# Reordering the first products, transposes and loads of a routed two-layer kernel

## The edit

On TensorE, first_product(0) and high_product(0) stand ahead of the transposes of groups 1 and 2, high_product(1) behind last_product(0), and two of twelve warm-up transposes are gone. Group 1's x^T is copied by VectorE instead of ScalarE. ScalarE issues the load of w_in ahead of that of the indices. On SyncE's queue b_last goes behind x of group 2, wo_early of experts 0 and 1 ahead of gb0 and bo, and w_first of group 4 ahead of the 2 MB wo. On GpSimd group 2's bias adds go behind group 0's inverse deviations. The waits on xT_copied and mid_passed are renumbered to match.

```diff
             load_x(1)
-            sp.dma_start(flat(b_last[:, 0:3, :]), row(rows0, 0, 3 * H)).then_inc(b_last_loaded, 16)
             sp.dma_start(flat(w_mid[:]), w0[:, 7 * H:9 * H]).then_inc(w_mid_loaded, 16)
             load_x(2)
+            sp.dma_start(flat(b_last[:, 0:3, :]), row(rows0, 0, 3 * H)).then_inc(b_last_loaded, 16)
...
             load_x(3)
+            load_wo_early(0, ex)
             sp.dma_start(flat(gb0_row[:]), row(rows0, 3 * H, 2 * H)).then_inc(gb0_loaded, 16)
             sp.dma_start(flat(bo_row[:]), row(rows1, 0, E * H)).then_inc(bo_loaded, 16)
-            load_wo_early(0, ex)
...
             load_w_hid(4, 2)
+            load_w_first(4)
             sp.dma_start(wo_sb[:], wo).then_inc(wo_loaded, 16)
             load_w_hid(6, 2)
-            load_w_first(4)
...
             add_last_bias(0)
             add_last_bias(1)
-            add_last_bias(2)
             invert_deviation0_of_pair(0)
             invert_deviation0_of_pair(1)
+            add_last_bias(2)
...
             pe.wait_ge(ident_made, 1)
-            keep_warm(12)
+            keep_warm(10)
             transpose_x0(0)
             pe.wait_ge(idx_ready, 1)
             c0, br0 = load_branches(0)
             transpose_x0(1)
             c1, br1 = load_branches(1)
-            transpose_x(1)
             pe.wait_ge(w_in_loaded, 16)
             first_product(0)
             high_product(0)
-            first_product(1)
-            transpose_x(2, range(0, 2))
+            transpose_x(1)
+            transpose_x(2)
             pe.wait_ge(w_mid_loaded, 16)
             mid_product(0, c0)
-            transpose_x(2, range(2, 4), after_mid=True)
-            high_product(1)
+            first_product(1, after_mid=True)
             pe.wait_ge(w_last_loaded, 16)
             pe.wait_ge(zeroed, ZEROED)
             last_product(0, br0)
+            high_product(1)
             first_product(2)
...
+            act.dma_start(flat(w_in[:, 0:3, :]), w0[:, 0:3 * H]).then_inc(w_in_loaded, 16)
             act.dma_start(flat(raw_idx[:]), indices.rearrange("(a b) n -> a (b n)", a=1)).then_inc(idx_loaded, 16)
-            act.dma_start(flat(w_in[:, 0:3, :]), w0[:, 0:3 * H]).then_inc(w_in_loaded, 16)
...
             copy_xT0(0)
             copy_xT0(1)
-            copy_xT(1)
...
             copy_w_first(2)
+            copy_xT(1)
             copy_xT(2)
```

More of the change, by code:

```diff
@@ L370, in transpose_x, with first_product @@
                     mm.then_inc(xT_done, 2)
-            def first_product(n):
-                if n in (2, 3):
-                    pe.wait_ge(xT_copied_by_dve, n - 1)
+            def first_product(n, after_mid=False):
+                if n in (1, 2, 3):
+                    pe.wait_ge(xT_copied_by_dve, n)
                 elif n > 0:
-                    pe.wait_ge(xT_copied, 4 if n == 1 else 2 * n - 2)
+                    pe.wait_ge(xT_copied, 2 * n - 4)
                 if n >= 3:
@@ L384, in first_product @@
                     mm = nc.tensor.matmul(at_lo[n][:, j, :], w_first[:, n % 3, j, :], xT[:, n % 2, j, :], start=True, stop=True)
+                    if after_mid and j == 0:
+                        mm.then_inc(mid_passed, 1)
                 mm.then_inc(first_done, 1)
@@ L537, in _ @@
             last_product(3, br3)
-            pe.wait_ge(xT_copied, 6)
+            pe.wait_ge(xT_copied, 4)
             transpose_n(2)
@@ L553, in _ @@
                     if n + 1 < NG:
-                        pe.wait_ge(xT_copied, 2 * n)
+                        pe.wait_ge(xT_copied, 2 * n - 2)
                     else:
@@ L715, in copy_xT @@
                 dve.wait_ge(xT_done, 2 * n + 2)
-                dve.wait_ge(hi_done, n - 1)
+                if n > 1:
+                    dve.wait_ge(hi_done, n - 1)
                 nc.vector.tensor_copy(xT[:, n % 2], at_xT[n][:]).then_inc(xT_copied_by_dve, 1)
```

## The program it belongs to

```python
# layer 0, c = branch of the sequence
out_nr  = gelu(x @ w1_nr + b1_nr) @ w2_nr + b2_nr
out_tsr = gelu(x @ w1_tsr + b1_tsr) @ w2_tsr + b2_tsr
h = gelu(x @ w1_sr + b1_sr)            # 256 features
h = gelu(h @ w2_sr + b2_sr)
out_sr = h @ w3_sr + b3_sr
y = x + where(c == 0, out_nr, where(c == 1, out_tsr, where(c == 2, out_sr, 0)))
x = layernorm(y, 1e-5) * gamma + beta
# layer 1, e = expert of the sequence
h = gelu(x @ Wi[e] + bi[e])            # 512 features
r = h @ Wo[e] + bo[e] + x
x = layernorm(r, 1e-12) * gamma[e] + beta[e]
```

## The kernel as it stood

| | before |
|---|---|
| median of 3 runs | 104.5 us (103.76 to 104.8) |
| profiled execution | 103.66 us, span 101.5 us |
| TensorE matmul busy | 93.4 us (92%) |
| VectorE busy | 69.3 us (68%) |
| ScalarE busy | 67.3 us (66%) |
| GpSimd busy | 65.2 us (64%) |
| granted TensorE clock, mean | 0.986 of full speed |

### Its profile

One profiled execution on the slowest core, in us unless ns is written; L12 is line 12 of the kernel. 1 busy time (PEld: TensorE's weight loads), 2 busy tenths in 40 slices (PEclk: granted clock), 3 DMA queues, 4 the chain that ended last, 5 costly groups with the idle time before them and its releaser, 6 DMA issues.

```text
span 101.5 us, 3211 instructions
## 1 busy us (share of the span) xinstructions
PE 93.4 (92%) x766; PEld 88.3 (87%) x766; DVE 69.3 (68%) x276; ACT 67.3 (66%) x206; POOL 65.2 (64%) x133
## 2 busy tenths in 40 slices
PE   3989999999998799999999999999999999999910
PEld 3876758999887799999999999999999999999900
DVE  2153495969362967298838955398968988849891
ACT  0645775982977479958985777949966757857500
POOL 4009966499899299819990899239915984904350
PEclk9999999999999999999999999999999999999995
DMA  2999899899999777488764341625466523030311
GB/s 60 268 297 338 263 387 322 278 386 429 414 351 278 208 177 262 134 271 279 276 192 131 89 120 43 190 94 132 124 167 195 140 85 103 0 110 0 103 52 52
DMA packets 18309, 19.78 MB, mean 195 GB/s; under 512 B 1650, under 2 KB 13170, under 8 KB 18162
## 3 DMA queue, kind: packets, MB, share of 16 engines
q1 hardware_dynamic: 17856, 19.29, 60.2%
q10 hardware_dynamic: 434, 0.27, 1.1%
HBM read 17.45 MB, written 2.10 MB: 193 GB/s over the span
## 4 chain that ended last, share of the span: by engine, by line
PE 59%; SPq 19%; DMA 10%; issue 5%; DVE 3%; POOLq 1%; POOL 1%; DVEq 0%
PE p_out L478 23%; PE p_hid L458 23%; DMA w_first<-in_w_dram 10%; SPq L207 4%; PE p_lo L384 4%; PE p_last L431 4%; SPq L199 3%; SPq L170 3%; PE p_t L447 2%; SPq L212 2%; SPq L192 2%; PE p_t L366 1%; PE p_lo L419 1%; SPq L219 1%; SPq L236 1%
## 5 line engine op out<-in xcount | busy, mean ns | idle before, releaser
L633 ACT ACTIVATE hidT<-p_hid,b_hid 128x128 f32<-128x128 f32 x128 | 36.3, 388 | 8.8 <-PE p_hid L458 8.7
L458 PE MATMUL p_hid<-x1T,w_hid 128*128 128x128 f32 x256 | 33.9, 275 | 0.0
L458 PEld LDWEIGHTS p_hid<-x1T,w_hid 128*128 128x128 f32 x256 | 31.1, 192 | 0.1
L478 PE MATMUL p_out<-wo_sb,hidT 128*128 x216 | 28.6, 275 | 0.0
L478 PEld LDWEIGHTS p_out<-wo_sb,hidT 128*128 128x128 f32 x216 | 26.3, 192 | 0.0
L277 POOL TENSOR_TENSOR tok<-tok,b_last 128x128 f32<-128x128 f32 x32 | 13.5, 455 | 6.0 <-DMA b_last<-in_rows_dram 6.0
L303 POOL TENSOR_TENSOR tok<-tok,bo_row 128x128 f32<-128x128 f32 x32 | 14.0, 469 | 0.0
L782 DVE SCALAR_TENSOR_TENSOR tok<-tok,mv,g_row 128x128 f32<-128x128 f32 x32 | 12.9, 443 | 0.1
L312 POOL TENSOR_TENSOR rstd<-var,minus_half 128x2 f32<-128x2 f32 x15 | 10.8, 717 | 2.2
L742 DVE TENSOR_TENSOR tok<-p_last,tok 128x512 f32<-128x512 f32 x7 | 4.8, 686 | 10.4 <-PE p_last L431 5.7
L761 DVE TENSOR_SCALAR n_tok<-tok,mv,rstd 128x128 f32<-128x128 f32 x28 | 9.0, 383 | 3.1 <-POOL rstd L284 3.1
(11 more groups left out here) (93 smaller groups left out, 123.3 us busy)
## 6 DMA issues: line engine op xcount, KB each, us to landing
w_hid<-in_wi_dram SPq DMA_DIRECT2D x32, 256.0 KB, 4.0
wo_sb<-in_wo_dram SPq DMA_DIRECT2D x1, 2048.0 KB, 12.2
tok<-in_x_dram SPq DMA_DIRECT2D x7, 256.0 KB, 5.4
out_dram<-tok SPq DMA_DIRECT2D x7, 256.0 KB, 2.3
w_first<-in_w_dram SPq DMA_DIRECT2D x20, 64.0 KB, 3.5
wo_early<-in_wo_dram SPq DMA_DIRECT2D x4, 256.0 KB, 6.6
bo_row<-in_rows_dram SPq DMA_DIRECT2D x1, 512.0 KB, 6.7
g_row<-in_rows_dram SPq DMA_DIRECT2D x1, 512.0 KB, 5.7
```

The source lines that it names most:

```text
L458: mm = nc.tensor.matmul(p_hid[i % 2][:, k, :], w_hid[:, i % SLOTS, k * P:(k + 1) * P], x1T[:, i, :], start=True, stop=True)
L478: mm = nc.tensor.matmul(out_at, hidT[:, i % 2, k, :], second, start=(k == 0), stop=(k == KI - 1))
L633: nc.scalar.activation(hidT[:, i % 2, k, :], p_hid[i % 2][:, k, :], ACT.Gelu, bias=b_hid[:, bass.ds(e, 1), k]).then_inc(hidT_ready, 1)
```

## A guess before measuring

The prediction took TensorE, busy 92% of the span, as the bound: 104.5 - 0.8 (sooner start) - 0.9 (w_first wait gone) + 0.2 (wo and other new waits) = 103.0 us, range 101.9 to 104.5 us.

## On the chip

The edit cost 2.0% of the run time.

| | before | changed |
|---|---|---|
| median of 4 runs | 104.13 us (102.66 to 104.80) | 105.39 us (104.89 to 105.54) |
| profiled execution | 103.66 us, span 101.5 us | 105.43 us, span 103.6 us |

The changed kernel is slower: 1.0205 of the time before, with a 95% interval of 1.0144 to 1.0266, so slower by 1.4 to 2.7%.

A forecast was written before the change was run, and what follows sets the result against it.

The forecast's parts named there:

- first_product(0) starts 0.9 us sooner: Kernel start: first_product(0) begins once its first weight copy is done, an estimated 5.6 us instead of 6.57 us.
- strongest counter-case: Start: indices land behind w_in, weight copies start about 1 us late, TensorE waits longer for wo; about 105.6 us.
- 0.8 us carried to layer 1's first transposes: Layer 1's first transposes, at 15.21 us before: the sooner start reaches them as 0.8 us, helped by earlier inverse deviations.
- The wait of 0.88 us for w_first of group 4 goes: Before first_product(4): TensorE's 0.88 us wait goes, as w_first's loads precede the 2 MB wo load; counted as 0.9 us.
- what is lost or won before 33 us moves the end by as much: From 33.54 to 92.77 us the chain is almost only TensorE's matmuls, so earlier gains or losses reach the end whole.
- 0.2 us off for waits on wo: Output product: wo lands near 33.1 us, needed about 33.7 us; 0.2 us added to the time for new waits.

## Review

### Why the prediction was wrong

Forecast was 103.0 us, faster; measured were 105.39 us, slower, beside 104.13 us before. The main cause is the pace of TensorE in the first products, which the forecast took as given: first_product(0) and high_product(0), the first matmuls with weights, ran at half the pace, and from the start of the one to the transposes behind the other took 9.89 - 6.34 = 3.55 us instead of 8.32 - 6.57 = 1.75 us (before, first_product(1) stood there). With six extra transposes, and no wait for the indices, ahead of these products, and the indices as late as in the changed kernel, the same products took 1.13 and 1.02 us and the kernel 103.41 us, 1.98 us less.

- **first_product(0) starts 0.9 us sooner: 0.23 us came (6.57 to 6.34 us).** The step counted on weight copies at 5.37 us as before. The copies need the indices, and the load of those, issued behind that of 192 KB on the same queue, ended at 3.88 us instead of 1.98 us, of which its later issue (1.21 instead of 0.75 us) is 0.46 us; the copies began at 5.96 us. The Trainium skill, DMA: Bandwidth & Descriptors, Queues, rings and completion order, says that each DMA engine takes the descriptors of one issuer's ring in order; the other 1.4 us agree. The forecast named this lateness as its strongest counter-case, for about 105.6 us, but with weight copies 1 us late (they were 0.6 us late) and wo as what TensorE would then wait for, which never happened. That its time lies near the measured 105.39 us is luck.
- **No term for TensorE's pace: the step that failed.** The forecast took the durations at the full pace from the trace before and kept them in an order with more idle time ahead. After the change TensorE waited 0.92 us for the indices between the two pairs of group 0's transposes, and the full pace came at about 11 us instead of within the transposes that began at 5.80 us; the products took 1.8 us more for it.
- **0.8 us carried to layer 1's first transposes: they came 2.7 us later (15.21 to 17.94 us).** Most is the pace. But with the pace restored they still came at 15.91 us, 0.7 us later than before. In that run high_product(1), 0.86 us of TensorE, now stands between last_product(0) and these transposes, where before it stood ahead of last_product(0); and VectorE's normalised pair was ready at 15.05 us, so it was TensorE's order that held them back. GpSimd's earlier inverse deviations had nothing to give there.
- **The wait of 0.88 us for w_first of group 4 goes: right.** It is gone from the trace after, and in the kernel with the pace restored too. That what is lost or won before 33 us moves the end by as much held as well: 2.93 us lost less 0.88 us won is 2.05 us, and the span grew by 2.1 us.
- **0.2 us off for waits on wo: not needed.** wo was issued 4.0 us later, not 2.3, but was in flight for 9.6 us instead of 12.2, and landed about 5 us ahead of use. No trace taken with w_first(4) ahead of wo shows TensorE waiting for wo.

The 0.88 us won and the first hidden product's 0.89 us of delay at full pace (16.72 to 17.61 us) cancel: without the loss of pace the change was worth nothing that the runs can tell, 1.0013 of the time before with an interval of 0.9932 to 1.0095.

What stays open is what decides when the pace rises. Putting back the indices' place, the two warm-up transposes or group 1's transposes, each alone, left gaps of 0.6 to 0.9 us and the lower pace in the one traced run of each. But a gap is not sure to cost the pace: the kernel before with only the load of w_in ahead of that of the indices had a gap of 0.77 us and the full pace, which came at 5.19 us, and up to 5.57 us its TensorE had done the same work at the same times as that of the changed kernel with twelve warm-ups, where it came at 9.88 us. So TensorE's own work up to then does not decide it alone, and one trace for each kernel cannot tell how often each pace comes. That a gap tips the scale rests on one comparison: with the six extra transposes and late indices there was no gap before the pace rose, and four runs took 103.19 to 103.70 us; with the same program on TensorE and early indices there was one of 0.78 us, and four took 104.70 to 105.38 us. The runs of the kernel before lie from 102.66 to 104.97 us; that some of them lost the pace too would fit, but no trace shows it.

### What to carry to other kernels

Before a reordering at the start of a kernel is priced, look at what keeps TensorE at work until its pace has risen: here the products behind an idle stretch of under 1 us ran at half the pace, about 1.7 us longer, in five traces, though not in a sixth. Read the pace from the durations of equal instructions, since the granted clock printed 1.00 at either level here. Run each kernel several times, since the pace can differ for the same work. And look at what a load of a few hundred bytes, on which everything hangs, waits for behind a large one on the same queue (1.9 us here), but check what its new place does to the loads beside it: with the extra transposes in place, putting it ahead again held up the x tiles, and that kernel took 105.28 us instead of 103.41 us.

### What the runs showed of the hardware

- The granted clock was printed as 1.00 while 128x512 matmuls took 1061 ns instead of 594 ns: the trace has no clock record before 10.96 us, where the full pace came.
- After the same work on TensorE up to 5.57 us, the full pace came at 5.19 us, in a gap of 0.77 us, in a run of one kernel, and at 9.88 us in a run of another.
- The load of the indices, 0.2 KB, landed 1.9 us later behind one of 192 KB on the same queue, 0.46 us of it by its later issue.
- With the indices first, the second pair of group 0's x tiles in turn held TensorE until 4.97 and 5.14 us, while with w_in first and no wait for the indices it ran at 4.34 us, though these tiles are issued on another queue. The cause is not shown.
- The 2 MB load of wo, issued 4.0 us later, landed 1.4 us later: it was in flight for 9.6 us instead of 12.2 us.
